# A fused attention and modulated-FFN layer on eight cores: TensorE's waits at the two starts of the first FFN pass name older counts

## The diff under test

Three waits of TensorE name other counts. At the start of the first pass, it waits for the last attention tile's end on VectorE and ScalarE instead of everything emitted up to the FFN. At the start of every second half, it waits for the last gelu on ScalarE and for the last attention tile on VectorE instead of everything emitted so far on both, which in the first pass includes the 32 groups of mW2. The loads, the matmuls, the builds and their order on each engine are the same.

```diff
                 cx.wait("tensor", "d_m1%d" % bpar, "d_xtf")
                 if sc == 0 and fb == 0:
-                    cx.wait_at("tensor", "v", attn_v)
-                    cx.wait_at("tensor", "a", attn_a)
+                    cx.wait_at("tensor", "v", bk["xattn_v"][-1])
+                    cx.wait_at("tensor", "a", bk["tile_a"][-1])
                 if fb == 0 and bk["out_v"]:
                     cx.wait_at("tensor", "v", bk["out_v"][-1])
...
                 cx.wait("tensor", "d_m2%d" % mpar)
                 if ft == 0:
-                    cx.wait("tensor", "a", "v")
+                    cx.wait_at("tensor", "a", bk["gelu_a"][-1])
+                    cx.wait_at("tensor", "v", bk["xattn_v"][-1])
                     cx.wait_at("tensor", "v", bk["m2row_v"])
```

## The computation

```python
xn = layernorm(x)                                # x: (4, 4096, 1024)
g  = (relu(xn @ gate_w1.T + gate_b1) @ gate_w2.T + gate_b2).mean(axis=1)   # (4, 8)
mW1 = W1 + einsum('be,efh->bfh', g, TW1)         # per sequence: 4096 x 1024
mW2 = W2 + einsum('be,ehf->bhf', g, TW2)         # per sequence: 1024 x 4096
mb1 = b1 + g @ Tb1;  mb2 = b2 + g @ Tb2
u   = gelu(xn @ mW1.T + mb1)
ffn = u @ mW2.T + mb2
out = x + attention(xn, window 16, 8 heads) + ffn
```

## Where the time went without the edit

| | |
|---|---|
| time, median of 2 runs | 3530.02 us (3518.06 to 3541.98) |
| profiled execution, its own time | 3542.97 us |
| its span, slowest core (core 1) | 3541.2 us |
| spans of the 8 cores | 3470.5 to 3541.2 us |
| TensorE busy | 1251.5 us (35%) |
| VectorE busy | 972.6 us (27%) |
| ScalarE busy | 365.9 us (10%) |
| DMA over the span | 475.33 MB, mean 134 GB/s |

### Its profile

How to read it: one execution, slowest core, us unless ns; L and a number is a source line. 1 busy time by engine, 2 the same in 40 slices (tenths; PEclk the granted TensorE clock), 3 DMA queues, 4 the chain that set the end, 5 groups by cost and what they waited for, 6 DMA issues and landing times.

```text
span 3541.2 us, 17506 instructions; the slowest of 8 cores (3470.5 to 3541.2 us)
## 1 busy us (share of the span) xinstructions
PE 1251.5 (35%) x5044; PEld 499.2 (14%) x5044; DVE 972.6 (27%) x943; ACT 365.9 (10%) x755; POOL 5.5 (0%) x11
## 2 busy tenths in 40 slices
PE   0342422652362346224431340000000358656475
PEld 0111111221121112111210110000000113222131
DVE  1011010135325412541454224344554200000000
ACT  1111120310120012002110110000000002010010
POOL 0000000000000000000000000000000000000000
PEclk9776766875765566558655675555555777978788
DMA  9323124025416621662356657877777554464544
GB/s 183 72 48 95 50 64 52 0 74 193 131 35 206 178 93 40 209 191 71 111 174 200 161 152 225 212 212 222 247 237 227 162 126 90 98 119 82 123 95 107
DMA packets 466034, 475.33 MB, mean 134 GB/s; under 512 B 362579, under 2 KB 362963, under 8 KB 465812
## 3 DMA queue, kind: packets, MB, share of 16 engines
q1 hardware_dynamic: 345060, 248.90, 26.6%
q10 hardware_dynamic: 116400, 214.81, 20.8%
q0 software_dynamic: 4480, 10.50, 2.0%
HBM read 357.91 MB, written 42.01 MB: 113 GB/s over the span
## 4 chain that ended last, share of the span: by engine, by line
DMA 34%; PE 27%; DVE 16%; ACT 6%; SPq 6%; issue 6%; ACTq 4%; DVEq 0%
DMA O_s<-TW 22%; DVE accv_s L90 8%; PE pA L74 6%; DMA O_s<-m2d 6%; SPq L95 6%; PE pB L74 5%; PE pC L74 5%; ACTq L95 4%; PE pU L74 4%; PE pD L74 4%; DVE rz_s L90 3%; PE pE L74 3%; DMA O_s<-xad 2%; DVE mwov_s L90 2%; DMA xnd<-xnb_s 2%
## 5 line engine op out<-in xcount | busy, mean ns | idle before, releaser
L90 DVE SCALAR_TENSOR_TENSOR accv_s<-O_s,gbc_s,accv_s 128x1024 f32<-128x1024 f32 x448 | 575.3, 1284 | 668.6 <-DMA O_s<-TW 644.6
L74 PE MATMUL pA<-O_s 128*128 128x512 bf16 x640 | 206.0, 446 | 373.3 <-DMA O_s<-m1d 167.5
L74 PE MATMUL pA<-m2rowb_s,e0bf_s 128*128 128x512 bf16 x4 | 1.8, 440 | 702.6 <-DVE mwov_s L90 699.0
L74 PE MATMUL pU<-rz_s,e0f_s 128*128 128x512 f32 x64 | 59.6, 1086 | 379.3 <-DVE rz_s L90 379.3
L74 PE MATMUL pB<-O_s 128*128 128x512 bf16 x640 | 189.4, 415 | 0.0
L90 DVE TENSOR_TENSOR O_s<-pA,O_s 128x512 f32<-128x512 f32 x4 | 2.8, 692 | 650.0 <-PE pU L74 650.0
L85 ACT ACTIVATE O_s<-pA,mb_s 128x512 bf16<-128x512 f32 x64 | 44.0, 687 | 1273.9 <-PE pA L74 1273.9
L74 PEld LDWEIGHTS pA<-O_s 128*128 128x128 bf16 x640 | 67.6, 109 | 513.8 <-issue 481.8
L74 PE MATMUL pC<-gb1r_s,e0bf_s 128*128 128x512 bf16 x32 | 13.8, 432 | 350.6 <-DMA xt_s<-xnd 343.7
L90 DVE TENSOR_SCALAR_CACHE_REDUCE junk_s<-O_s 128x1024 f32<-128x1024 f32 x32 | 38.8, 1214 | 329.3 <-ACT hrelu_s L85 328.2
L90 DVE RECIPROCAL rz_s<-pE 1x512 f32<-1x512 f32 x32 | 104.8, 3311 | 80.7 <-PE pE L74 80.7
(11 more groups left out here) (135 smaller groups left out, 1426.7 us busy)
## 6 DMA issues: line engine op xcount, KB each, us to landing
O_s<-TW SPq DMA_DIRECT2D x256, 512.0 KB, 5.9
O_s<-TW ACTq DMA_DIRECT2D x256, 512.0 KB, 6.4
O_s<-x SPq DMA_DIRECT2D x16, 1024.0 KB, 6.0
accv_s<-W SPq DMA_DIRECT2D x32, 512.0 KB, 4.3
accv_s<-W ACTq DMA_DIRECT2D x32, 512.0 KB, 5.0
xnd<-xnb_s ACTq DMA_DIRECT2D x32, 256.0 KB, 3.6
O_s<-x ACTq DMA_DIRECT2D x16, 512.0 KB, 3.9
xad<-O_s ACTq DMA_DIRECT2D x16, 512.0 KB, 3.0
```

Of the source, the lines that this page charges most:

```text
L74: i = self.eng.matmul(out, lhsT, rhs, start=start, stop=stop, skip_group_check=skip)
L90: i = getattr(self.eng, name)(*args, **kw) if self.on(who) else None
```

## A guess before measuring

The builds of mW2 were taken to set the pace, with TensorE idle for 674 us and DMA at a share of 0.75. 3530 - 63 (chunks moved under the builds) + 12 (contention) = 3479 us, range 3450 to 3525 us.

## Measured

The edit saved 1.2% of the run time.

The changed kernel takes 3486.57 us in the median of 11 runs, the kernel before 3526.09 us in the median of 10. The ratio is 0.9884 with a 95% interval of 0.9847 to 0.9921: 41 us less (28 to 54), faster beyond the measurement's scatter and within 2%. Some executions of every kernel are longer because a core or a die ran slower in them; every ratio here is of the others, and so it need not be the quotient of two medians, which for the kernels of the experiments take in all executions.

What follows compares the result with a forecast made beforehand.

Steps and rivals of the forecast that it cites:

- The first half's wait brings nothing: First pass's start: loosening TensorE's wait gains nothing, as the first load of m1d, behind a later group's store, comes later anyway.
- 24 of the second half's 32 chunks leave the end: First pass's second half: chunks 0 to 23 run under the builds, 70 us off the end, 7 us back, net 63 us.
- The other passes keep their length: Passes after the first: their length was forecast to stay unchanged.
- 12 us of contention: Builds of mW2: 22 loads moved in take 30 us of engine time, of which 12 us come back as delay.
- the free quarter of the engines' time swallows 18 of the 30 us: Builds of mW2: a quarter of DMA engine time, 168 us, is free, so only 12 of the loads' 30 us delay them.
- The strongest way to be slower: Builds of mW2: 22 transposed loads hold the engines for 126 us, all of it delaying the builds: 3593 us.

## Review

### Why the prediction was right

The main cause of the 41 us is this: the wait at the start of the first pass's second half held TensorE until all 32 groups of mW2 were built, though its first 24 of 32 chunks needed only part of them. Releasing it took 63 to 68 us off the stretch behind the last build (739.2 and 734.5 us with the old wait, 671.1 us changed, means of eight cores), and the 22 transposed loads that came along into the builds gave some 20 to 30 us of it back. With the release but no loads the kernel took 0.983 of the time before, 59 to 61 us less; with the loads but no release it took 1.0083, 29 us more; with this wait alone changed, 33 us less (0.9907, 0.9866 to 0.9948).

- **The first half's wait brings nothing: right.** The forecast argued that the first load of m1d is issued behind a still later group's store, so data comes last anyway. With this wait alone changed the ratio is 1.0002 (0.9966 to 1.0039), and TensorE's idle time before the FFN's first matmul is 77.3 us before and 77.0 us after, ended by that load both times. A wait that isn't the last to end can be loosened for free, and for nothing.
- **24 of the second half's 32 chunks leave the end, 70 us, less 7 us for the last store and a load that no longer lies ready, net 63 us: right.** The second half's piece behind the builds went from 94 to 32 us in the two traces, 62 us, and the store and load in front of chunk 24 took 3.27 and 4.50 us. The eight-core means say 63 to 68 us, the times of the kernel without the early loads 59 and 61 us.
- **The other passes keep their length: right.** The stretch behind the builds holds the later three passes too, and it shrank by the 63 to 68 us of the line above, of which the first pass alone explains 62.
- **12 us of contention: the term that was mis-sized; it measured 29 us (16 to 42) with the loads alone added, and 20 to 26 us as the difference between the changed kernels with and without them (each uncertain by some 25 us).** The engine time of the 22 loads was put at 30 us, from a stretch where transposed loads run without the builds (1.35 us each). Among the builds, the share of their queue q1 rose from 1.0% of 620 us with two such loads to 9.8% with 24 (means of eight cores), (9.8 - 1.0)% x 620 / 22 = 2.5 us each, some 55 us in all. That step failed, by nearly a factor of two. The other step was that the free quarter of the engines' time swallows 18 of the 30 us, six tenths. It was a guess and came out near: 20 to 26 of the 55 us came back as time, and 29 of 56 us where the loads were added alone, so between a half and six tenths was swallowed, as far as these intervals tell. The loads of TW, four in flight, gate the multiply-adds, and with the early loads beside them they landed in 7.2 us instead of the 6.5 to 6.8 us without (means of eight cores).
- **The strongest way to be slower, all of a loaded engine's time counted as delay, 126 us: did not come.** That number was from two loads on one core, at 5.7 us each; 22 more loads took 2.5 us each, and the delay was 20 to 29 us. The forecast had argued that much of the 5.7 us was waiting and not work; the runs fit that, without measuring the waiting by itself.

With the right price the sum would have been 3530 - 63 + 29 = 3496 us, or 3487 us with the 20 us; 3486.6 us was measured and 3479 us forecast. The differences are within the interval of 13 us on either side and the 4 us between the two medians of the kernel before. The price was too small by 8 to 17 us, which is small beside the gain, so the direction and the size held.

### What to carry to other kernels

A wait for "all that was emitted so far" on a semaphore also waits for every unrelated job that was emitted in between; where a long producer stands there, name the count of the last thing that is really needed, and see first in the chain or the waits that this wait is the one that ends last. Work moved under a stretch that lives on DMA brings its loads with it: price them by engine time as seen beside such traffic (2.5 us a load here, not 1.35), and expect a good part of that back as delay even where a quarter of the engines' time looks free: 20 to 29 us of some 55 here. What is left behind the last producer is one store, one load and the last chunks, so the order in which the producer finishes its parts sets the gain.

### What the runs showed of the hardware

- A transposed load of 256 KB that lands in 3.4 us (median of all, before) took 7.8 to 11.4 us in the median of a core among the builds, and each held the 16 engines for about 2.5 us instead of 1.35. On one core, 22 plain copies of as many bytes with two transposed loads cost 28 us of the queue's engine time, and 24 transposed loads 48 us.
- TensorE's matmuls beside the builds left VectorE's rate alone: 225 multiply-adds in 620 us with about 200 matmuls, 226 with none (means of eight cores).
- The builds scatter between executions: 666.5 to 682.8 us in the mean of eight cores, without any early loads. A stage's gain of under 20 us isn't to be read from one pair of traces.
- The scatter comes by pairs of cores. In the three traces without early loads, cores 0 and 1, 2 and 3, 4 and 5, 6 and 7 agree in the length of their builds within 11 us, most within 6, while pairs of one execution differ by up to 48 us (651 to 699 us). So a mean of eight cores stands for some four independent values here.
